# Attention: VectorE's side work cut into short pieces between the row maxima, GpSimd's projection work moved ahead of its scatters

### What does this kernel compute?

```python
# attention: 8 heads of 16 features, two maps per head
a1 = softmax(einsum('bhqd,bhkd->bhqk', q1, k1) / scale)
a2 = softmax(einsum('bhqd,bhkd->bhqk', q2, k2) / scale)
attn = a1 - lam.reshape(1, H, 1, 1) * a2
o = einsum('bhqk,bhkd->bhqd', attn, v)
xn = group_norm(o, 4 groups) * gn_w + gn_b
h = h + xn @ out_w.T + out_b
# routing: layer norm of h, 64 logits, softmax, six best, a slot in the expert's queue
router_logits = einsum('bsd,ed->bse', layernorm(h), router_w) + bias
topk_p, topk_i = top_k(softmax(router_logits), 6)
topk_p = topk_p / (sum(topk_p) + 1e-9)
slot = rank of the (token, expert) pair among its expert's; kept if slot < C
```

### What was edited?

No arithmetic changes. On VectorE the blocks between two maxima are cut in pieces: `split_rows` in two (units 3, 4), `output` in three (10, 11, 12), the layer-norm statistics of the new tokens in three (5, 6, 7). The statistics before routing leave unit 15 of group 3 for units 0 to 2 of the next step; routing goes on at units 12 to 15 of group 0, 0 to 2, 5 to 9 and 13 to 15 of group 1 and 0 of group 2, where it had ended at unit 6 of group 1. The group-norm scale is taken one unit later, with what follows. On GpSimd the first projection remainder stands ahead of the wait for the scatters, the last one ahead of all scatters of group 2, and the group norm's root comes right at the start of its work in group 3: the scatters are split 10, 0, 9, 5 in place of 4, 6, 5, 4, 5.

```diff
-                        if (g, u) == (3, 13):
+                        if (g, u) == (3, 14):
...
-                        for j, when in enumerate(((1, 5), (1, 12), (2, 1), (2, 8))):
+                        for j, when in enumerate(((1, 5), (1, 12), (2, 3), (2, 9))):
...
-                        if (g, u) == (3, 10):
+                        if (g, u) == (3, 12):
...
-                        if (g, u) == (0, 13):
+                        if (g, u) == (1, 1):
                             act.wait_ge(shifted_ready, b + 1)
...
-                    pool.wait_ge(rows_out, b + 1).then_inc(pool_passed, 1)
+                    pool.wait_ge(r_chain, r_count(b, 8)).then_inc(pool_passed, 1)
...
                 if g == 1:
+                    if F:
+                        take_rest(t + 1, 0)
+                        low(t + 1, 0)
                     if earlier and routed_to_slots(t - 3):
                         pool.wait_ge(scattered, 16 * QT * TOPK * (t - 2)).then_inc(pool_passed, 1)
                         pool.memset(freed[:], 0.0).then_inc(rows_free, 1)
                     if F:
-                        take_rest(t + 1, 0)
-                        low(t + 1, 0)
                         take_rest(t + 1, 1)
                         low(t + 1, 1)
                         take_rest(t + 1, 2)
-                cuts = (0, 4, 10, 15, 19)
+                cuts = (0, 4, 10, 10, 19)
                 sent = routed and routed_to_slots(t - 2)
                 if g == 2:
                     if F:
                         low(t + 1, 2)
-                    if sent:
-                        scatter(t - 2, par, *cuts[0:2])
-                    if F:
                         take_rest(t + 1, 3)
                         low(t + 1, 3)
                     if sent:
-                        scatter(t - 2, par, *cuts[1:3])
+                        scatter(t - 2, par, cuts[0], cuts[2])
                 if g == 3:
                     b = t - 1
                     if sent:
...
 
-            def stats(b):
-                dve.wait_ge(htok_ready, b + 1)
-                for q in range(QT):
-                    last = dve.bn_stats(fstats[:, q, :], htok[:, q, :])
-                last.then_inc(f_stats, 1)
+            def stats(b, part):
+                if part == 0:
+                    dve.wait_ge(htok_ready, b + 1)
+                if part < 2:
+                    for q in (2 * part, 2 * part + 1):
+                        last = dve.bn_stats(fstats[:, q, :], htok[:, q, :])
+                    if part == 1:
+                        last.then_inc(f_stats, 1)
+                    return
                 dve.wait_ge(f_stats, b + 1).then_inc(dve_passed, 1)
...
-            def split_rows(n):
-
+            def split_rows(n, part):
...
+            def output(n, gg, part):
...
-                    if u == 3 and has(t, g, "Mprev"):
-                        split_rows(mn)
-                    if u == 10 and has(t, g, "Xprev"):
-                        if pg == 0 and not (isinstance(t, int) and pb == 0):
+                    if u in (3, 4) and has(t, g, "Mprev"):
+                        split_rows(mn, u - 3)
+                    if u in (10, 11, 12) and has(t, g, "Xprev"):
+                        if u == 10 and pg == 0 and not (isinstance(t, int) and pb == 0):
                             dve.wait_ge(t_turned, pb)
-                        output(pn, pg)
+                        output(pn, pg, u - 10)
                     b = t + 1
                     if has(t, g, "F"):
-                        if (g, u) == (0, 5):
-                            stats(b)
+                        if g == 0 and u in (5, 6, 7):
+                            stats(b, u - 5)
...
-                        if (g, u) == (3, 9):
+                        if (g, u) == (3, 10):
...
-                        if (g, u) == (3, 14):
+                        if (g, u) == (3, 15):
...
+                    b = t - 2
+                    if has(t, g, "R"):
+                        if (g, u) == (0, 0):
                             dve.wait_ge(h2_ready, b + 1)
-                            for q in range(QT):
+                            for q in (0, 1):
+                                dve.bn_stats(tstats[:, q, :], h2c[:, q, :])
+                        if (g, u) == (0, 1):
+                            for q in (2, 3):
                                 last = dve.bn_stats(tstats[:, q, :], h2c[:, q, :])
                             last.then_inc(t_chain, 1)
+                        if (g, u) == (0, 2):
                             dve.wait_ge(t_chain, 3 * b + 3).then_inc(dve_passed, 1)
                             for q in range(QT):
                                 last = dve.bn_aggr(tmv[:, q, :], tstats[:, q, :])
                             last.then_inc(t_var, 1)
-                            if isinstance(t, int) and t == B:
+                            if isinstance(b, int) and b == B - 1:
                                 dve.wait_ge(t_rstd, B)
                                 dve.wait_ge(rows_free, B)
                                 for q in range(QT):
-                                    last = dve.tensor_scalar(R[1 - par][:, q, :], h2c[:, q, :], tmv[:, q, 0:1],
+                                    last = dve.tensor_scalar(R[par][:, q, :], h2c[:, q, :], tmv[:, q, 0:1],
                                                              trstd[:, q:q + 1], ALU.subtract, ALU.mult)
                                 last.then_inc(z2_ready, 1)
-                    b = t - 2
-                    if has(t, g, "R"):
-                        if (g, u) == (0, 11):
+                        if (g, u) == (0, 12):
                             dve.wait_ge(logit_done, b + 1)
                             dve.tensor_tensor(logit[:, :, 0:E], psC[:, 0:QT * E].rearrange("p (q e) -> p q e", q=QT),
                                               rbias[:].unsqueeze(1).to_broadcast([P, QT, E]), ALU.add
                                               ).then_inc(r_chain, 1)
+                        if (g, u) == (0, 13):
                             dve.wait_ge(r_chain, r_count(b, 1)).then_inc(dve_passed, 1)
-                            for q in range(QT):
+                            for q in (0, 1):
+                                dve.max(top[:, q, :], logit[:, q, 0:E])
+                        if (g, u) == (0, 14):
+                            for q in (2, 3):
                                 last = dve.max(top[:, q, :], logit[:, q, 0:E])
                             last.then_inc(r_chain, 1)
-                        if (g, u) == (0, 12):
+                        if (g, u) == (0, 15):
                             dve.wait_ge(r_chain, r_count(b, 2)).then_inc(dve_passed, 1)
-                            first = top[:, :, 0:1]
-                            dve.tensor_tensor(prob[:, :, E:E + 8], top[:], first.to_broadcast([P, QT, 8]), ALU.subtract)
-                            dve.tensor_tensor(prob[:, :, 0:E], logit[:, :, 0:E], first.to_broadcast([P, QT, E]),
+                            greatest = top[:, :, 0:1]
+                            dve.tensor_tensor(prob[:, :, E:E + 8], top[:], greatest.to_broadcast([P, QT, 8]),
+                                              ALU.subtract)
+                            dve.tensor_tensor(prob[:, :, 0:E], logit[:, :, 0:E], greatest.to_broadcast([P, QT, E]),
                                               ALU.subtract).then_inc(shifted_ready, 1)
+                        if (g, u) == (1, 0):
                             dve.wait_ge(shifted_ready, b + 1).then_inc(dve_passed, 1)
                             dve.memset(top[:, :, TOPK:8], UNPICKED).then_inc(r_chain, 1)
-                        if (g, u) == (0, 13):
                             dve.wait_ge(r_chain, r_count(b, 3)).then_inc(dve_passed, 1)
-                            for q in range(QT):
+                            for q in (0, 1):
+                                dve.match_replace(repl[:, q, :], top[:, q, :], logit[:, q, :], TAKEN)
+                        if (g, u) == (1, 1):
+                            for q in (2, 3):
                                 last = dve.match_replace(repl[:, q, :], top[:, q, :], logit[:, q, :], TAKEN)
                             last.then_inc(r_chain, 1)
-                        if (g, u) == (0, 14):
+                        if (g, u) == (1, 2):
                             dve.wait_ge(r_chain, r_count(b, 4))
                             dve.wait_ge(macc_ready, b + 1)
                             dve.tensor_tensor(M[:], repl[:, :, 0:E], logit[:, :, 0:E], ALU.not_equal
                                               ).then_inc(mask_ready, 1)
-                        if (g, u) == (1, 0):
+                        rank = psC[:, 0:QT * E].rearrange("p (q e) -> p q e", q=QT)
+                        if (g, u) == (1, 5):
+                            dve.wait_ge(rank_done, b + 1)
+                            if not (isinstance(b, int) and b == 0):
+                                dve.wait_ge(picks_kept, b)
```

(61 more changed lines are left out.)

### What did one profiled run look like?

How to read it: one execution, slowest core, us unless ns; L and a number is a source line. 1 busy time by engine, 2 the same in 40 slices (tenths; PEclk the granted TensorE clock), 3 DMA queues, 4 the chain that set the end, 5 groups by cost and what they waited for, 6 DMA issues and landing times. The chain is left out here.

```text
span 1478.5 us, 26463 instructions
## 1 busy us (share of the span) xinstructions
PE 1325.4 (90%) x8628; PEld 818.5 (55%) x8628; DVE 1007.7 (68%) x2231; ACT 695.0 (47%) x1330; POOL 536.1 (36%) x607
## 2 busy tenths in 40 slices
PE   6999999999984799888898989788399999999994
PEld 5999999999981223333333333222256555544442
DVE  6566666666651778988797888694267775577775
ACT  3433443344332367777686767567144444222221
POOL 2211121112103412466767676544100000377774
PEclk9999999999995799999999999899599999999997
DMA  7960000000005354361716254300278888567898
GB/s 213 407 243 1 0 0 0 0 0 0 0 2 108 68 83 89 54 138 46 142 38 125 67 90 92 62 10 6 72 280 283 283 283 279 171 189 189 185 174 93
DMA packets 99821, 168.82 MB, mean 114 GB/s; under 512 B 20143, under 2 KB 61494, under 8 KB 96534
## 3 DMA queue, kind: packets, MB, share of 16 engines
q1 hardware_dynamic: 90518, 152.18, 36.5%
q0 software_dynamic: 9216, 15.58, 7.0%
HBM read 95.97 MB, written 74.97 MB: 116 GB/s over the span
## 5 line engine op out<-in xcount | busy, mean ns | idle before, releaser
L1197 DVE TENSOR_REDUCE nm<-ps_m 128x1 f32<-128x512 f32 x512 | 328.4, 682 | 83.3 <-PE ps_m L754 80.6
L937 ACT ACTIVATE ex<-ps_e 128x512 f32<-128x512 f32 x512 | 288.3, 597 | 121.4 <-PE ps_e L769 119.1
L754 PE MATMUL ps_m<-stack 96*128 96x512 bf16 x512 | 200.9, 397 | 48.1 <-DVE nm L1197 29.5
L1779 POOL DMA_INDIRECT got<-expert_out,idx x144 | 142.6, 990 | 260.5 <-DMA expert_out<-yt 216.9
L769 PE MATMUL ps_e<-stack 98*128 98x512 bf16 x512 | 197.3, 387 | 13.5 <-ACT ex L937 10.8
L209 PE MATMUL y<-conv_w,X 128*128 (+1 forms) x1536 | 183.1, 276 | 0.0
L209 PE MATMUL y<-conv_w,hidden 128*128 (+1 forms) x1536 | 182.0, 275 | 0.0
L209 PEld LDWEIGHTS y<-conv_w,X 128*128 128x128 f32 x1536 | 177.9, 193 | 0.0
L161 POOL TENSOR_TENSOR X<-X,gb 128x512 f32<-128x512 f32 x64 | 66.4, 1038 | 306.0 <-PE y L209 306.0
L209 PEld LDWEIGHTS y<-conv_w,hidden 128*128 128x128 f32 x1536 | 176.6, 192 | 0.0
L1064 POOL DMA_INDIRECT dispatched<-R,sidx x144 | 142.2, 987 | 62.1 <-issue 52.0
(11 more groups left out here) (208 smaller groups left out, 1966.7 us busy)
## 6 DMA issues: line engine op xcount, KB each, us to landing
dispatched<-zrow SPq DMA_DIRECT2D x48, 512.0 KB, 5.8
stack<-parts_scratch SPq DMA_DIRECT2D x192, 128.0 KB, 6.1
rows<-dispatched SPq DMA_DIRECT2D x32, 768.0 KB, 5.2
expert_out<-yt SPq DMA_DIRECT2D x32, 768.0 KB, 3.8
gates_spread<-dense_gates SPq DMA_DIRECT2D x128, 128.0 KB, 3.6
parts_scratch<-parts SPq DMA_DIRECT2D x32, 384.0 KB, 2.8
wgu<-in_experts_gu SPq DMA_DIRECT2D x64, 128.0 KB, 2.0
wdn<-in_experts_down SPq DMA_DIRECT2D x64, 64.0 KB, 1.8
```

The source lines that it names most:

```text
L754: pe.matmul(ps_m[M_BANK[u]][:], stack[par][2 * mp_][0:KT, h, q * P:(q + 1) * P], stack[par][2 * mp_ + 1][0:KT, h, :], start=True, stop=Tru ...
L937: act.activation(ex[:, 4 * (c % 2) + u % 4, :], ps_e[u % 2][:], ACT.Exp, scale=float(HD) ** -0.5).then_inc(exp_done, 1)
L1197: dve.tensor_reduce(nm[:, g % 2, u:u + 1], ps_m[M_BANK[u]][:], AX.X, ALU.max, negate=True).then_inc(max_ready, 1)
L1779: pool.indirect_dma_start(got[m % NG][:, k, :], None, dram["rows_y"], bass.IndirectOffsetOnAxis(ap=idx[:, m, k:k + 1], axis=0)).then_inc(g ...
```

### What were the times without the change?

| | before |
|---|---|
| median of 3 runs (range) | 1479.0 us (1477.49 to 1482.46) |
| the profiled execution's own time / its span | 1480.27 us / 1478.5 us |
| busy TensorE / VectorE / ScalarE / GpSimd, whole span | 90% / 68% / 47% / 36% |
| mean granted TensorE clock | 0.952 |

### What was predicted before the run?

Attention was taken as paced by VectorE and TensorE in turn, neither full. Gains of 3.4 us a step less a 1 us later GpSimd chain gave 2.4 us, over about seven steps 17 us: 1479 - 17 = 1462 us, range 1446 to 1480.

### Faster or slower?

New time over old: 1.0076, so slower.

| | before | after |
|---|---|---|
| median of 7 runs (range) | 1477.49 us (1469.82 to 1482.46) | 1486.55 us (1484.86 to 1492.56) |
| ratio to before, 95% interval | | 1.0076, 1.0048 to 1.0104 |
| the profiled execution's own time / its span | 1480.27 us / 1478.5 us | 1484.86 us / 1483.0 us |

The kernel became 0.76% slower. The two profiled executions lie closer together (4.6 us) than the medians (9.1 us): that of before is above its median, that of after is the shortest of its seven. So the traces are used for where time went, and the ratios for how much in all.

A forecast was written before the change was run, and what follows sets the result against it.

The forecast's parts named there:

- strongest rival: TensorE stops at unit 9, ScalarE stands some 4 us for the remainder: net loss 1 us a step, 1486 us; slower 0.14.
- the stand for the group norm's root: VectorE stands 1.64 us for the root GpSimd computes late; putting it ahead of nine scatters wins about 1.2 us.
- the block of statistics at the step's end: h2c, statistics and aggregation keep TensorE idle 1.77 us, then the clock falls; statistics in single pieces win 1.5 us.
- the cut routing block in group 1: Cutting the routing block in group 1 keeps the transposed scores flowing and may give another 0.7 us.
- The loss per step: GpSimd's chain from the router's normalisation to the first projection remainder ends 1 us later, all on the path.
- TensorE's stand at unit 9 for the router's rows: Part of the strongest rival: TensorE stops in order at unit 9 for the router's normalised rows; no separate size.
- seven equal steps: The net gain of 2.4 us a step was counted over about seven full steps, giving 17 us.

The follow-up runs named there:

- VectorE's part alone: The changed kernel with GpSimd's work back in the order of the kernel before; 1496.62 us, ratio to the kernel before 1.0129.
- GpSimd's part alone: The kernel before with only GpSimd's work in the new order, its VectorE, ScalarE and TensorE kept; 1484.77 us, ratio to the kernel before 1.0047.

### Why the prediction failed

The forecast was 1462 us and faster; the kernel became slower, 1486.55 us (ratio 1.0076, 1.0048 to 1.0104). It had named the mechanism of the loss as its strongest rival (ScalarE stands longer for the remainder, deadlines come earlier, 1486 us) and gave it too small a place: a chance of 0.14 to anything slower, and 1 us a step in the sum. That this figure meets the measured time is luck: it stood for a loss of 1 us in each of seven steps, while one step became 3.8 us shorter, four became 0.7 to 2.1 us longer, and 4.5 us came behind the last step.

**The main cause.** In group 1 of a step ScalarE must turn a projection's remainder into bf16 in unit 5, and GpSimd, which computes it, comes to it only after the router's normalisation, the norm of the new tokens, the mask sums and five scatters left from the last step. In the changed kernel ScalarE stands 3.23 us for it, TensorE 2.92 us behind it, and then works at its lower clock for some 3 us (matmuls 0.43 us apart for 0.22); group 1 grew by 15.8 us over the attention. This uses up what the other groups win (15.1 us), so that the attention from its first to its last maximum takes 530.1 us for 529.5; nearly all of the 4.6 us by which the profiled execution is longer than that of the kernel before lie in the way out (below). With only those five scatters (1.28 us each from one to the next) moved behind the remainder, the stand was gone, group 1 fell from 20.3-21.7 to 17.7 us, the granted clock of the group rose from 0.92 to 1.00, and the kernel took 1475.75 us, 0.9986 of before (0.9966 to 1.0006). That gives back a little more than the measured loss, though the way out is as long as in the changed kernel.

**The gains: near in sum, not in all terms.** The sum had 3.4 us a step: 1.2 for the stand for the group norm's root, 1.5 for the block of statistics at the step's end, 0.7 for the cut routing block in group 1. Groups 0, 2 and 3 of a full step are 0.5, 0.5 and 2.3 us shorter, 3.3 us in all. In the 17 us about a step's end the granted clock rose from 0.90 to 1.00 and VectorE's busy time from 12.55 to 14.37 us. The one full step without leftover scatters shows the gain bare: 66.7 to 62.9 us. There group 3, where the first two terms lie, is 2.3 us shorter, and group 1, where the third lies, 0.2 us. Group 2 wins 0.5 to 0.8 us, which the sum did not have. And the root's stand went with VectorE's part alone (in all full steps but one) as with GpSimd's part alone: either is enough.

**The loss per step: the step that failed.** It was put at 1 us, for a GpSimd chain from the router's normalisation to the first remainder that ends 1 us later. Group 1 of steps 3 to 6 grew by 3.9 to 5.3 us. The remainder indeed came 1.1 us later (25.1 us into the step for 23.9). But two things were left out of the sum. The units in front of it got shorter, so the deadline came 0.9 us earlier (22.4 us for 23.3): time won on VectorE ahead of a fixed GpSimd chain turns into waiting. And the stand passes on to TensorE and takes its clock down: after 2.92 us of standing its matmuls started 0.43 us apart for 0.22. TensorE's stand at unit 9 for the router's rows, which the rival also named, was small in these steps, 0.5 to 1.2 us.

**VectorE's pieces are not at fault in themselves.** All of them were in the kernel with the five scatters moved, which was level with the kernel before. But without GpSimd's reordering they cost more, not less: 1496.62 us, with ScalarE's stand at 4.55 us and a second one, in group 2, of 2.47 us (1.5 before). With the statistics before routing put back at the end of the step, that kernel took 1490.28 us and the stand was 3.64 us, so their move explains a part; the earlier deadline is the larger one. The two parts of the change are not a sum: GpSimd's alone gave 1484.77 us.

**What the prediction did not look at: step 7 and the way out.** It counted seven equal steps. At step 7 TensorE stands 8.03 us for the router's rows in place of 3.60, since GpSimd begins them 13.9 us into the step for 9.4: it has nine scatters in a row in front of them, and in them a stop of its queue (7.63 us; 10.19 us before; see the last section). From the last maximum to the experts' index cast the time grew from 56.1 to 60.5 us. With GpSimd's order alone step 7 grew by 4.9 us and the way out by 6.2, which made a kernel with shorter steps slower by 0.47%.

Of the 4.5 us of the way out, 1.0 us is the order of gates and rank on VectorE. Another 4.2 us is there when TensorE comes to the router's rows, 10.5 us after the last maximum for 6.3, and 0.7 us is won back behind them. For the 4.2 us the traces show two costs that stand in for each other. One is TensorE's stand for the rows, behind GpSimd's nine scatters. The other is a lower clock: ScalarE waits for the residual sum, now in unit 15, TensorE stands 1.32 us behind it (0.61 before), and in three of the five traces with that stand the clock then falls. In the changed kernel the clock is 0.78 and 0.87 in the two 5-us stretches after the last maximum (1.00 before), and the stand for the rows is 0.80 us. With the five scatters moved the clock stays at 1.00 and the stand is 2.01 us, way out 60.6 us. With the nine scatters moved as well the stand is gone and the clock 0.87 and 0.50, way out 60.3 us. With the group norm and residual sum put back TensorE stands 2.86 us for the rows, and the clock is 0.50 for the ten us behind, way out 66.1 us. With VectorE's part alone there is neither, and it is 58.1 us. This is read from one trace each; a kernel with both put back was not run. The way out and step 7 are also why the kernel with the five scatters moved is level with before and not faster: they take back 7.9 of the 11.2 us that steps 2 to 6 win.

### What carries over to other kernels?

Before forecasting a gain from a smoother engine, take the longest chain on another engine that ends at a fixed point of the loop, and write down when it ends and when it is due; what shortens the loop without shortening that chain comes back as a stand. Work that nobody waits for (here five scatters) belongs behind the first thing that somebody waits for, and gaps of an engine between two dependent pieces are where it costs nothing. A stand in front of TensorE is to be counted with the slower matmuls after it, and the first, last and odd steps by themselves.

### What did the runs show of the hardware?

In all eight traces GpSimd's queue of scatters stops once, in front of the 114th of the 144, with nothing in the profile that it waits for. GpSimd and TensorE in the kernel before:

```profile
932.99 0.97 POOL L1064 DMA_INDIRECT dispatched<-R,sidx  x1 [0.30 <-issue]
944.15 0.99 POOL L1064 DMA_INDIRECT dispatched<-R,sidx  x1 [10.19 <-issue]
...
951.33 1.11 PE L690 MATMUL psC<-ident,R 128*128 128x128 f32 x4 [3.60 <-POOL R L1113]
```

In the changed kernel TensorE's line there is:

```profile
955.77 1.11 PE L690 MATMUL psC<-ident,R 128*128 128x128 f32 x4 [8.03 <-POOL R L1111]
```

The gap is 10.19 us in the kernel before, 7.63 us in the changed kernel and 7.3 to 10.7 us in the others, always at the same count; the scatter behind it starts 5.5 to 11.0 us into step 7, so not at the same time; elsewhere scatters in a row follow each other after 0.30 us. The router's normalisation is behind it in the queue, so TensorE stands in step 7. The Trainium skill, "GPSIMD Engine Reference", section "4. When to use GPSIMD", says that the descriptors of such a DMA are made by GpSimd's own cores, so a DMA takes time of the engine that issues it. The traces agree as far as they go: a scatter keeps GpSimd busy for 0.97 us, and the normalisation begins only after the last two scatters behind the gap. What makes the gap was not tested.
